# Two-layer gated cross-attention block: masking scaled by the negative root factor with a running minimum, and head 0's masking ahead of a reciprocal

### What is the reference?

```python
scale = jnp.float32(np.sqrt(HEAD_DIM))                     # 128
q = (text_hidden @ Wq) ...                                 # 4 x 16 heads x 256 x 128
k = (vision_tokens @ Wk) ...; v = (vision_tokens @ Wv) ...  # 8 heads, each used by 2 query heads
scores = jnp.einsum('bhtd,bhsd->bhts', q, k) / scale
scores = jnp.where(mask, scores, -jnp.inf)
attn = jnp.nan_to_num(jax.nn.softmax(scores, axis=-1), nan=0.0)
out = jnp.einsum('bhts,bhsd->bhtd', attn, v)
return out.transpose(0, 2, 1, 3).reshape(B, T_text, N_HEADS * HEAD_DIM) @ Wo
```

### Which lines change?

The masking operation multiplies by the negative root factor and keeps the row minimum, so that its result is the exponential's bias; the operation on line 997 goes. Each half signals for itself, so the exponential waits for each half by itself, and the other counts follow. On VectorE the masking for head 0 stands ahead of the reciprocal instead of behind it; for head 1 the order stays.

```diff
             def exp1(n, p):
-                act.wait_ge(s_mx, n + 1)
                 for c in range(2):
-                    act.activation(Pr[:, p, c, :], Sm[:, p, c, :], ACT.Exp, bias=nmx1[:, p, c:c + 1], scale=SCALE,
+                    act.wait_ge(s_mx, 2 * n + c + 1)
+                    act.activation(Pr[:, p, c, :], Sm[:, p, c, :], ACT.Exp, bias=nmx1[:, p, c:c + 1], scale=-1.0,
                                    accum_out=sm1[:, p, c:c + 1]).then_inc(s_E, 1)
...
-            def mask_max(n, p, b, tally):
+            def mask_max(n, p, b):
                 dve.wait_ge(s_S, n + 1)
                 passed(dve)
                 for c in range(2):
-                    tally.mark(dve.tensor_tensor_reduce(Sm[:, p, c, :], bank[p][:, c * S:(c + 1) * S], maskb[:, b, :],
-                                                        1.0, -3e38, ALU.add, ALU.max, mx1[:, p, c:c + 1]))
-                tally.sync()
-                dve.tensor_scalar(nmx1[:, p, :], mx1[:, p, :], -SCALE, None, ALU.mult).then_inc(s_mx, 1)
+                    dve.tensor_tensor_reduce(Sm[:, p, c, :], bank[p][:, c * S:(c + 1) * S], maskb[:, b, :],
+                                             -SCALE, 3e38, ALU.add, ALU.min, nmx1[:, p, c:c + 1]).then_inc(s_mx, 1)
...
+                        if hh == 0 and not (last and b == B - 1):
+                            mask_max(n + 2, hh, (b + 1) % B)
                         if not (last and b == B - 1 and hh == 1):
                             inverse_sum(n + 1, (hh + 1) % 2)
                         if hh == 1:
                             if not (last and b >= 2):
                                 kvq_evac(m + 2, (b + 2) % B)
                             prob_rest(n, hh)
-                        if not (last and b == B - 1):
-                            mask_max(n + 2, hh, (b + 1) % B, tally)
-                        if hh == 0:
+                            if not (last and b == B - 1):
+                                mask_max(n + 2, hh, (b + 1) % B)
+                        else:
                             if not (first and b == 0):
                                 out_rest(m - 1, (b - 1) % B)
                             prob_rest(n, hh)
...
             def scores(n, m, b, hh, first=False):
                 if not first:
-                    pe.wait_ge(s_mx, n - 1)
+                    pe.wait_ge(s_mx, 2 * n - 2)
```

More of the change, by code:

```diff
@@ L153, in flamingo @@
         QK = 2 * 2 * HD + HD
-        mx1 = sb("mx1", [P, 2, 2])
         nmx1 = sb("nmx1", [P, 2, 2])
@@ L1016, in _ @@
             ln_scale(2, 1)
-            mask_max(0, 0, 0, own)
+            mask_max(0, 0, 0)
             kvq_evac(1, 1)
             inverse_sum(0, 0)
-            mask_max(1, 1, 0, own)
+            mask_max(1, 1, 0)
             xt_split(1)
@@ L1035, in x3_stats, with group @@
                 ln_stats(2 * b + 1)
-            def group(g, tally, first=False, last=False):
+            def group(g, first=False, last=False):
                 for b in range(B):
@@ L1057, in group @@
                             x3(m - 2, (b - 2) % B)
-            group(0, own, first=True)
-            start = own.n
+            group(0, first=True)
             with dve.Fori(1, KVH - 1) as g:
[L1062 to L1065, removed]
+                group(g)
+            group(KVH - 1, last=True)
             ln_variance(0)
@@ L1530, in _ @@
             turn_half(0)
-            pe.wait_ge(s_mx, B * HEADS)
+            pe.wait_ge(s_mx, 2 * B * HEADS)
             pe.wait_ge(s_g1, 16)
```

### What does the profiler show before the change?

One profiled execution on the slowest core, in us unless ns is written; L12 is line 12 of the kernel. 1 busy time (PEld: TensorE's weight loads), 2 busy tenths in 40 slices (PEclk: granted clock), 3 DMA queues, 4 the chain that ended last, 5 costly groups with the idle time before them and its releaser, 6 DMA issues.

```text
span 650.0 us, 12557 instructions
## 1 busy us (share of the span) xinstructions
PE 556.4 (86%) x3403; PEld 469.5 (72%) x3403; DVE 398.4 (61%) x1386; ACT 271.0 (42%) x686; POOL 287.8 (44%) x351
## 2 busy tenths in 40 slices
PE   5787999967899999999999996856878888887877
PEld 3656888857798888898889885435666676666736
DVE  4645755576787778787778777961333334343347
ACT  2533443334666666665666652211223222232220
POOL 5120555532334242434333331014767777776640
PEclk9987899988999999999999999895989999999898
DMA  9530654000101010100100001112767777777556
GB/s 289 192 129 5 125 154 127 27 0 1 38 2 38 0 36 0 36 25 12 36 0 0 0 2 61 53 47 71 223 186 231 234 222 227 224 226 218 189 203 270
DMA packets 46476, 67.55 MB, mean 104 GB/s; under 512 B 8027, under 2 KB 30622, under 8 KB 46449
## 3 DMA queue, kind: packets, MB, share of 16 engines
q1 hardware_dynamic: 40176, 51.87, 26.1%
q0 software_dynamic: 6272, 15.35, 7.5%
HBM read 56.34 MB, written 12.95 MB: 107 GB/s over the span
## 4 chain that ended last, share of the span: by engine, by line
PE 29%; DVE 29%; issue 16%; DMA 12%; ACT 8%; POOL 3%; DVEq 1%; POOLq 1%; ACTq 0%; SPq 0%
DVE Sm L994 7%; DMA Sb<-rows_d,idx_now 6%; ACT Pr L723 5%; PE bank L1337 5%; PE bank L1339 5%; DMA G<-rows_d,idx_now 5%; PE bank L1338 5%; DVE PrTl L977 4%; PE bank L1603 4%; DVE nmx L997 3%; DVE Kl L977 2%; DVE OTl L977 2%; PE bank L1594 2%; PE bank L1585 2%; DVE Ql L977 2%
## 5 line engine op out<-in xcount | busy, mean ns | idle before, releaser
L518 POOL TENSOR_SCALAR Pr<-Pr,rs,flag 128x256 f32<-128x256 f32 x128 | 70.3, 560 | 128.4 <-DVE rs L1002 128.4
L723 ACT ACTIVATE Pr<-Sm,nmx 128x256 f32<-128x256 f32 x128 | 64.1, 502 | 75.6 <-DVE nmx L997 75.4
L1158 DVE TENSOR_SCALAR yw<-bank,gate_of 128x256 f32<-128x256 f32 x64 | 30.9, 483 | 94.8 <-PE bank L1603 94.8
L567 POOL DMA_INDIRECT y_d<-yw,dest x64 | 65.3, 1021 | 34.8 <-issue 19.6
L1594 PE MATMUL bank<-gT,w_sb 128*88 128x128 f32 x512 | 70.9, 284 | 1.0 <-ACT gT L794 0.9
L1594 PEld LDWEIGHTS bank<-gT,w_sb 128*88 128x88 f32 x512 | 65.7, 165 | 7.9 <-ACT gT L794 2.2
L1603 PE MATMUL bank<-w_sb,hT 88*128 88x256 f32 x256 | 69.0, 393 | 0.8 <-DVE yw L1158 0.8
L798 ACT ACTIVATE hT<-bank 88x256 f32<-88x256 f32 x64 | 24.3, 380 | 93.7 <-PE bank L1594 78.8
L994 DVE CUSTOM_DVE_ANT_0 Sm<-bank,maskb 128x256 f32<-128x256 f32 x128 | 49.0, 419 | 5.2 <-PE bank L1339 2.8
L1603 PEld LDWEIGHTS bank<-w_sb,hT 88*128 88x128 f32 x256 | 45.0, 196 | 5.4 <-issue 1.3
L1441 PE MATMUL bank<-ident,Pr 128*128 128x128 f32 x256 | 39.1, 275 | 9.4 <-DVE PrTl L977 8.6
(11 more groups left out here) (250 smaller groups left out, 1556.3 us busy)
## 6 DMA issues: line engine op xcount, KB each, us to landing
w_sb<-in_w SPq DMA_DIRECT2D x64, 176.0 KB
w_sb<-in_w SPq DMA_DIRECT2D x64, 160.0 KB
Sb<-score_d SPq DMA_DIRECT2D x8, 512.0 KB, 10.7
work<-y_d SPq DMA_DIRECT2D x4, 768.0 KB, 6.4
wqkv_sb<-in_wqkv SPq DMA_DIRECT2D x8, 320.0 KB, 3.0
w_sb<-in_w SPq DMA_DIRECT2D x9, 256.0 KB, 8.4
work<-in_wo SPq DMA_DIRECT2D x1, 2048.0 KB, 11.1
vo_d<-work SPq DMA_DIRECT2D x1, 2048.0 KB, 7.1
```

The lines of the kernel that those rows point to most:

```text
L518: pool.tensor_scalar(Pr[:, p, c, :], Pr[:, p, c, :], rs1[:, p, c:c + 1], flag[:, b:b + 1], ALU.mult, ALU.mult).then_inc(s_P, 1)
L567: pool.indirect_dma_start(y_d, bass.IndirectOffsetOnAxis(ap=dest[u % RING][:, 0:1], axis=0), yw[u % RING][:, :], None, bounds_check=K1 * T ...
L723: act.activation(Pr[:, p, c, :], Sm[:, p, c, :], ACT.Exp, bias=nmx1[:, p, c:c + 1], scale=SCALE, accum_out=sm1[:, p, c:c + 1]).then_inc(s_ ...
```

### What were the times without the change?

| | |
|---|---|
| median of 3 runs | 646.57 us (646.32 to 649.66) |
| profiled execution, own time | 651.86 us |
| its span | 650.0 us |
| TensorE (PE) matmul busy | 556.4 us (86%) |
| VectorE (DVE) busy | 398.4 us (61%) |
| ScalarE (ACT) busy | 271.0 us (42%) |
| GpSimd (POOL) busy | 287.8 us (44%) |
| masking, line 994 | 128 instructions, 49.0 us, 419 ns each |
| exponential, line 723 | 128 instructions, 64.1 us, 502 ns each |

### What was expected?

The prediction took TensorE's idle time in the second attention as the bound: about 9 us, less perhaps half a microsecond that stays, so 8.5 us saved and 638.0 us, range 632.0 to 644.0 us.

### Did it help?

Change in run time: -2.8%.

The changed kernel took 630.58 us (median of 6 runs, 627.08 to 634.1) against 649.39 us (6 runs, 646.32 to 655.82) before: a ratio of 0.972, 95% interval 0.968 to 0.977. Each ratio in the experiments compares fast runs alone with those of the kernel before taken beside them (medians 649.65 us for the first four kernels, 647.81 us for the last two), while the time next to it is the median of all runs, which for four of the kernels include a slow one.

The account below looks back on a forecast made before the run.

Parts of the forecast that it names:

- TensorE has little room, 1.88 us in 50, so 9 us at most, perhaps more: Second attention: only TensorE's idle time can be won, about 9 us over some 240 us, more if some is hidden.
- TensorE bounds the stage: Second attention: TensorE, busy for 48.12 us of 50, was taken to limit the saving to its idle time.
- The chain from mask to exponential to reciprocal holds TensorE up: Each round of the second attention: this chain, on to normalising and transposes, holds TensorE up by about half a microsecond.
- Head 0's masking fills the 1.27 us in which VectorE waited, over a microsecond off the chain: VectorE, second attention: masking fills the wait for the exponential's sum; with the exponential's earlier start, over a microsecond is saved.
- Most of the 25 us of negations is not on TensorE's path: VectorE, second attention: removing 64 negations of 0.39 us each mostly doesn't shorten what TensorE waits for.
- The feared loss: Head 0's masking delays a ready reciprocal in half of 32 rounds, costing 7 us, giving 654 us; chance of slower 0.06.

Follow-up runs that it names:

- the first four kernels: New order alone, 637.15 us; new arithmetic alone, 638.37 us; output projection cut to one matmul in the kernel before, 656.29 us, and in the changed kernel, 628.06 us.
- the last two: The change with old order and joint wait put back, 635.41 us; the kernel before with the negation made by a `tensor_reduce`, 638.55 us.

### Why the prediction had the direction right and the size wrong

**The main cause.** In the kernel before, a round of the second attention took 7.45 us and was set by a ring of VectorE and ScalarE: masking, negation, exponential, reciprocal, masking of the other head, its negation and exponential, the copies of K and Q, their low parts and that of the probabilities, and masking again, each behind the one before it by a semaphore or by program order. TensorE's own work is 6.86 us a round: 53 matmuls, which in the changed kernel follow each other without a gap. The negation lay on that ring twice a round. Without it the round falls to 6.86 us, TensorE's own work: 16.6 us over the 28 rounds from the first to the 29th update of X, and the stage as a whole became 18.4 us shorter (244.1 to 225.7), beside 18.8 us between the medians. With only the negation removed (old order, exponential still waiting for both halves) the round was already 6.88 us and the kernel took 635.4 us, ratio 0.979.

**Why the negation cost so much.** On its own it takes 0.17 us. But in the kernel before this `tensor_scalar` from SBUF to SBUF, where it met a running GpSimd instruction, mostly ended when that one ended. Two rows:

```profile
262.11 1.57 POOL L503 TENSOR_TENSOR wql<-wqkv_sb,wqh 128x640 fp32r<-128x640 f32 x1 [0.42 <-ACT wqh L598]
...
271.24 0.17 DVE L997 TENSOR_SCALAR nmx<-mx 128x2 f32<-128x2 f32 x1
```

The negation that began at 262.73, beside the GpSimd instruction of 262.11 to 263.68, took 0.98 us and ended at 263.71; the one at 271.24, with none beside it, took 0.17 us. Of the 64 negations, 33 ended within 0.04 us of the end of a GpSimd instruction and took 0.55 us on average; the other 31 took 0.17 to 0.22 us. With the negation kept in its place but made by a `tensor_reduce`, all 64 took 154 to 157 ns and the round fell from 7.45 to 7.09 us. The Trainium skill, page "SBUF — State Buffer", section "Who interferes with whom", says that `tensor_scalar` can take the port pair that VectorE shares with GpSimd, and that whoever issues first has it for the whole instruction while the other is blocked, and that `tensor_reduce` never contends on this chip. The traces agree in the 33 held negations and the 64 reductions, 40 of which ran beside GpSimd; seven negations that began 0.04 to 0.09 us after a GpSimd instruction had begun were not held (0.19 to 0.22 us). So of the 0.59 us a round, taken away in this order, 0.36 us was, within 0.02 us per negation, the wait for GpSimd, 0.21 us was what was left of the negation (7.09 to 6.88 us), and the signal for each half gave 0.02 us; the last two are bounded by TensorE's 6.86 us and don't say what these parts cost on the ring.

**Step by step.**
- *TensorE has little room, 1.88 us in 50, so 9 us at most, perhaps more*: this term failed. The room was 0.59 of 7.45 us, 7.9%, twice the 3.8% read from matmul busy time. The forecast did say that hidden idle time could make the room larger, but gave it no size, and its range allowed a saving of at most 14.6 us. The record of a matmul of 256 columns lasts 0.28 us while the next one starts 0.117 us later, so the first 0.16 us of each stall look busy. The pitch of the matmuls gives the room: 39 at 0.117 us, 6 of 512 columns at 0.23 us and 8 transposes at 0.11 us are, as an estimate, 6.8 us of work in a round of 7.45 us. The weight loads moved with the round, 44.02 us in 50 before and 47.72 after, 8% apart, and so did the counts, 358 matmuls and 386; but the 5.98 us in 50 in which no weights were loaded before are not all room, as 2.28 us remain in the changed kernel, where TensorE has no gap. The Trainium skill, page "Perfetto Trace Analysis", section "Identifying the Most-Contended Engine", says that matmul busy time is not a good measure of how close TensorE is to its peak, and names weight-load busy time as one to use instead. The rows here agree, most clearly those with the negation made by a `tensor_reduce`: matmuls busy for 49.94 us of 50, weight loads for 46.46, with a round of 7.09 us.
- *TensorE bounds the stage*: wrong for the kernel before. The chain of waits went through VectorE and ScalarE, and leaving out 8 of a round's 53 matmuls gave nothing (656.3 us, ratio 1.008; rounds at full clock at most 0.13 us shorter for 0.94 us less work). It holds for the kernel after, where matmuls follow each other without a gap and the same cut shortened the round to 6.65 us.
- *The chain from mask to exponential to reciprocal holds TensorE up*: right, and the new arithmetic shortens it. That this chain closes on itself and sets the period of the round was not in the forecast.
- *Head 0's masking fills the 1.27 us in which VectorE waited, over a microsecond off the chain*: the new order alone does work (637.2 us, round 7.01 us), but on top of the new arithmetic it adds nothing: 6.86 us a round with it and without it. The two savings were added up in the forecast's chain, but the new arithmetic alone brings the round to TensorE's 6.86 us and the new order alone nearly does, and there the gain ends.
- *Most of the 25 us of negations is not on TensorE's path*: wrong. The 64 negations took 23.5 us, and the negation made up 8.1 to 9.0% of the chain in the three stretches from 180 to 370 us.
- The feared loss, head 0's masking holding up a reciprocal that was ready, did not come: in the round read, the row sum was there at 265.77 us and the reciprocal began at 265.91, and the exponential of head 1 starts 0.45 us after its masking began instead of 1.81 us.
- VectorE's load was not the point: with the order changed and every negation kept the kernel already gained 1.6%.

### What carries over to other kernels?

Work out TensorE's own time per round from the pitch of its matmuls and compare it with the round: its busy time hid half of the room here (3.8% seen, 7.9% there). Then ask the chain of waits whether TensorE is on it at all. The chain without matmuls was right that TensorE didn't set the round; but with the negation made by a `tensor_reduce` a chain of nothing but matmuls stood beside rounds 3.4% longer than TensorE's own work. If the chain is a ring through two other engines, the gain is the ring's length less TensorE's own time per round, and the savings of several parts don't add beyond that. A tiny `tensor_scalar` on such a chain can cost the rest of a GpSimd instruction, 0.37 to 1.00 us here in place of 0.17: look at the spread of its durations, not the mean, and use an instruction that doesn't wait for GpSimd, or fold it into its neighbour.

### What was not expected of the hardware?

Leaving out a seventh of TensorE's matmuls in the kernel before made it slower by 0.8% (0.4 to 1.3%), with the granted clock at a mean of 0.93 in the stretch from 200 to 250 us and at the 1.2 GHz level from 240 to 242 us; the round around it took 8.19 us in place of 7.70. A 128 x 2 negation stretched from 0.17 to 1.0 us by GpSimd was not expected either; the same negation as a row reduction did not vary by more than 3 ns.
